# Writing the parts of q and k once and copying them into seven slots at the load, with a new order of work

## The diff under test

There are seven slots where there were six, so that the parts stand in a regular pattern: q holds parts 0 and 1 alternately in slots 0 to 5, k holds parts 0, 1, 2 twice, and slot 6 pairs part 2 of q with part 0 of k. The contraction goes from 48 to 56 rows. For batches 1 to 7 each part of q and k is written to memory once, by three DMAs of 128 KB, and three pairs of loads copy it into its slots. Batch 0 keeps its images with copies, but ScalarE now issues its loads of k rows. The order of the work on every engine and the assignment of banks are new throughout; only the beginnings are shown.

```diff
-TERMS = 6
+TERMS = 7
...
+Q_SLOTS = (slice(0, 6, 2), slice(1, 6, 2), slice(6, 7))
+K_SLOTS = (slice(0, 7, 3), slice(1, 5, 3), slice(2, 6, 3))
+MAIN = 6 * HD
...
-            def image(b, j, part):
-                sp.wait_ge((p1_done, p2_done)[part], b)
-                slots = (Q_SLOTS, K_SLOTS)[j][part]
-                sp.dma_start(z_self[b][j].rearrange("s p c -> p s c")[:, slots, :],
-                             qk_parts[:, b % 2, j, part:part + 1, :].to_broadcast([P, SLOTS_OF_PART[part], S])).then_inc(z_out[b % 2][j], 16)
+            def image(b, part):
+                sp.wait_ge((p1_done, p2_done, p3_done)[part], b)
+                sp.dma_start(z_parts[b][:, 0, part, :, :].rearrange("j p c -> p j c"), qk_parts[:, b % 2, :, part, :]
+                             ).then_inc(z_out[b % 2][part], 16)
...
             def load_q(b):
-                sp.wait_ge(z_out[b % 2][0], images_out(b))
-                if b:
-                    sp.wait_ge(z_third_out[b % 2], thirds_out(b))
+                for part in range(2):
+                    sp.wait_ge(z_out[b % 2][part], images_out(b))
                 if b >= BUFS:
                     sp.wait_ge(*made(last_exponents(b - BUFS), b - BUFS))
+                parts = z_parts[b][0, :, 0:2, :, :].rearrange("o s (r a i) c -> o (s r) a (i c)", r=HD, a=2)
                 for a in range(2):
-                    sp.dma_start(q_rows[HALF * a:HALF * a + SROWS, b % BUFS, :, :],
-                                 z_self[b][0].rearrange("s (r a i) c -> (s r) a i c", r=HD, a=2)[:, a, :, :]).then_inc(q_in[b % BUFS], 16)
+                    sp.dma_start(q_rows[HALF * a:HALF * a + MAIN, b % BUFS, :, :],
+                                 parts[:, :, a, :].to_broadcast([3, 2 * HD, PER_HALF * S])).then_inc(q_in[b % BUFS], 16)
...
+            def load_tail(b):
...
+                ends = z_parts[b].rearrange("j o s p c -> (j o s) p c")[2:4, :, :].rearrange("n (r a i) c -> r n a (i c)", r=HD, a=2)
+                for a in range(2):
+                    sp.dma_start(qk_rows[HALF * a + MAIN:HALF * a + SROWS, b % BUFS, :, :, :], ends[:, :, a, :]
+                                 ).then_inc(tail_in[b % BUFS], 16)
...
+            load_wk()
             load_wq()
-            load_wk()
             load_xT(1)
             load_rope()
+            load_other_xT()
             load_ctxT()
-            load_cross()
-            load_other_xT()
             swap(1)
             first_image_q(0, 0)
+            load_cross()
             first_image_q(0, 1)
             first_image_q(0, 2)
-            load_k(0)
-            load_q(0)
+            first_load_q()
             swap(2)
...
             warm_up()
+            first_proj(0, 1)
+            v_proj(0)
             first_proj(0, 0)
             qk_proj(1)
-            first_proj(0, 1)
-            v_proj(0)
+            v_proj(7)
+            qk_proj(2)
...
+            def first_load_k():
+                act.wait_ge(z_first_out[1], 48)
+                act.wait_ge(k_ones, 1)
+                for a in range(2):
+                    nc.scalar.dma_start(k_rows[HALF * a:HALF * a + SROWS, 0, :, :],
+                                        z_first[1].rearrange("s (r a i) c -> (s r) a i c", r=HD, a=2)[:, a, :, :]).then_inc(k_in[0], 16)
...
+            clear_v()
+            clear_k()
             clear_kx()
-            clear_k()
-            clear_v()
-            clear_qx()
             rope_cosine(1)
```

More of the change, by code:

```diff
@@ L98, in rounds, with tails_in @@
     return sum(e % BUFS == b % BUFS and len(GROUPS[e]) > k for e in range(b + 1))
-Q_SLOTS = (slice(0, 3), slice(3, 6, 2), slice(4, 5))
-K_SLOTS = (slice(2, 5), slice(1, 6, 4), slice(0, 1))
-SLOTS_OF_PART = (3, 2, 1)
+Q_SLOTS = (slice(0, 6, 2), slice(1, 6, 2), slice(6, 7))
+K_SLOTS = (slice(0, 7, 3), slice(1, 5, 3), slice(2, 6, 3))
+SLOTS_OF_PART = ((3, 3, 1), (3, 2, 2))
+MAIN = 6 * HD
 def images_out(b):
-    return 32 * (b // 2 + 1) + (16 if b % 2 == 0 else 0)
-def thirds_out(b):
     return 16 * ((b + 1) // 2)
+def tails_in(b):
+    return 32 * sum(n % BUFS == b % BUFS for n in range(1, b + 1))
 USES = (
[22 rows of a table removed]
[22 rows of a table added]
 )
@@ L184, in sems @@
             return [sem(f"{name}{j}") for j in range(n)]
-        z_self = [nc.dram_tensor(f"z_self{b}", [2, TERMS, P, S], BF16, kind="Internal").ap() for b in range(B)]
+        z_first = nc.dram_tensor("z_first", [2, TERMS, P, S], BF16, kind="Internal").ap()
+        z_parts = [None] + [nc.dram_tensor(f"z_parts{b}", [2, 1, 3, P, S], BF16, kind="Internal").ap() for b in range(1, B)]
         z_qx = [nc.dram_tensor(f"z_qx{b}", [3, P, S], F32, kind="Internal").ap() for b in range(B)]
@@ L308, in build @@
         p1_done, r1_done, p2_done, p3_done = (sem(n) for n in ("p1_done", "r1_done", "p2_done", "p3_done"))
-        z_out, z_third_out = [sems(f"z{b}_out", 2) for b in range(2)], sems("z_third_out", 2)
-        q_in, k_in = sems("q_in", BUFS), sems("k_in", BUFS)
+        z_first_out, z_out = sems("z_first_out", 2), [sems(f"z{b}_out", 3) for b in range(2)]
+        q_in, k_in, tail_in = sems("q_in", BUFS), sems("k_in", BUFS), sems("tail_in", BUFS)
         aux_in = [sems(f"aux{k}_in", max(len(groups) for groups in GROUPS)) for k in range(BUFS)]
@@ L377, in image_third @@
[L377 to L380, removed]
+                sp.dma_start(z_first[0].rearrange("s p c -> p s c")[:, Q_SLOTS[part], :],
+                             qk_parts[:, b, 0, part:part + 1, :].to_broadcast([P, SLOTS_OF_PART[0][part], S])).then_inc(z_first_out[0], 16)
@@ L394, in load_k @@
-                if b:
-                    sp.wait_ge(z_third_out[b % 2], thirds_out(b))
+                for part in range(3):
+                    sp.wait_ge(z_out[b % 2][part], images_out(b))
                 sp.wait_ge(k_ones, 1)
@@ L501, in _ @@
-            image(2, 1, 1)
-            image_third(2)
+            image(2, 0)
+            image(2, 1)
+            load_x(1)
+            image(2, 2)
+            load_q(2)
             aux_other(0, 0)
             load_k(2)
-            load_q(2)
-            image(3, 0, 0)
-            image(3, 1, 0)
+            load_tail(2)
+            load_x(2)
             swap(4)
-            image(3, 1, 1)
-            image_third(3)
-            image(3, 0, 1)
+            load_x(0)
+            image(3, 1)
@@ L512, in _ @@
+            image(3, 0)
+            image(3, 2)
             aux_other(1, 0)
[L513 to L529 removed]
+            load_dense()
@@ L530, in _ @@
+            load_q(3)
+            load_k(3)
+            load_tail(3)
+            image(4, 0)
+            kx_image()
+            image(4, 1)
+            swap(5)
+            aux_other(2, 0)
+            image(4, 2)
+            load_q(4)
+            load_tail(4)
+            load_k(4)
+            image(5, 0)
+            load_kx(0)
+            image(5, 1)
+            other_kx_heads()
+            swap(6)
+            aux_other(3, 0)
             qx_image_high(0)
-            image(5, 0, 1)
@@ L532, in _ @@
-            aux_other(3, 0)
             qx_image_low(0)
-            image(5, 1, 1)
-            image_third(5)
+            load_q(5)
+            image(5, 2)
             load_qx(0)
-            image(5, 1, 0)
+            load_x(3)
+            load_kx(1)
+            load_k(5)
+            load_tail(5)
             swap(7)
[L539 to L544, removed]
+            qx_image_high(1)
@@ L545, in _ @@
             aux_other(4, 0)
+            qx_image_low(1)
             xaux(0)
-            qx_image_high(1)
-            image(6, 1, 1)
-            qx_image_low(1)
-            image(6, 0, 1)
-            image_third(6)
+            image(6, 0)
+            image(6, 2)
+            image(6, 1)
             load_qx(1)
+            load_q(6)
+            load_tail(6)
             load_k(6)
-            load_q(6)
-            image(7, 0, 0)
             load_kx(2)
-            load_x(2)
+            qx_image_low(2)
@@ L926, in _ @@
             max_transposes(1, 0)
-            max_scores(2, 1, 0)
-            max_scores(2, 2, 0)
-            exp_scores(0, 1, 1)
-            pv(0, 0)
-            max_scores(2, 2, 1)
-            max_scores(2, 0, 1)
-            pv(0, 1)
-            max_scores(2, 1, 1)
+            max_scores(2, 1, 1)
+            exp_scores(0, 0, 1)
+            max_scores(2, 3, 1)
+            pv(0, 3)
+            exp_scores(0, 1, 1)
+            max_scores(2, 2, 0)
+            max_scores(2, 0, 1)
+            pv(0, 0)
@@ L945, in _ @@
-            v_proj(6)
+            max_scores(3, 3, 0)
+            exp_scores(1, 3, 1)
+            pv(1, 0)
             max_transposes(2, 0)
             exp_scores(1, 2, 0)
-            max_scores(3, 2, 1)
-            pv(1, 0)
-            exp_scores(1, 2, 1)
-            max_scores(3, 1, 1)
+            max_scores(3, 3, 1)
+            max_scores(3, 2, 0)
             pv(1, 1)
             exp_scores(1, 3, 0)
-            max_scores(3, 2, 0)
+            max_scores(3, 0, 0)
```

(461 more changed lines are left out.)

475 lines of the change are left out of this document (203 added, 272 removed), and 44 rows, old and new, of the table USES.

## The program it belongs to

```python
x = _layernorm(x + _L0_attn_ref(x, ...))                     # self-attention
x = _layernorm(x + _L0_xattn_ref(x, ctx_1024, ctx_1024, ...)) # cross-attention, 64 keys, masked
x = _layernorm(x + _L0_ffn_ref(x, W1, b1, W2, b2))           # relu, 512 inner columns

def _L0_attn_ref(...):
    q, k, v = hidden @ Wq + bq, hidden @ Wk + bk, hidden @ Wv + bv   # split in 16 heads
    q = q * cos_pos + _rotate_half_interleaved(q) * sin_pos          # k likewise
    scores = einsum('bhqd,bhkd->bhqk', q, k) / sqrt(HD)
    return einsum('bhqk,bhkd->bhqd', softmax(scores), v)
```

## The kernel as it stood

| what | value |
|---|---|
| median of 2 runs | 213.84 us |
| the profiled execution: its own time, its span | 214.04 us, 212.1 us |
| TensorE busy | 193.4 us (91%) |
| VectorE busy | 159.8 us (75%) |
| ScalarE, GpSimd busy | 133.1 us (63%), 113.8 us (54%) |
| VectorE maxima of self-attention (L1601) | 64 of 1212 ns, 74.8 us busy |
| TensorE maxima scores (L665), exponent scores (L689) | 303 and 287 ns a matmul |
| DMA packets | 28465, of them 23694 under 2 KB; 28.68 MB |
| stores `z_self<-qk_parts` on the SyncE queue | 15 of 192 KB (4.3 us to landing), 22 of 128 KB (2.9 us) |
| loads `k_rows<-z_self`, `q_rows<-z_self` | 16 each of 192 KB, 3.8 and 4.3 us to landing |

### Profiler output for the unedited kernel

The page is one execution under the profiler, slowest core; times in us unless marked ns, Lnnn a source line. Parts: engine busy times, 40 slices in busy tenths (PEclk is TensorE's granted clock), DMA queues, the critical chain, the costliest instruction groups (busy, mean ns, idle before and its releaser), DMA issues.

```text
span 212.1 us, 5551 instructions
## 1 busy us (share of the span) xinstructions
PE 193.4 (91%) x1854; PEld 132.5 (62%) x1854; DVE 159.8 (75%) x340; ACT 133.1 (63%) x230; POOL 113.8 (54%) x161
## 2 busy tenths in 40 slices
PE   7989486999898889999998999999999999999991
PEld 5768252234444346466576765877768799888990
DVE  1274699999889999998996899852854578467844
ACT  2145562937769788589676948989757825655350
POOL 9969996975887985885021215250225413034513
PEclk9999757579699999999999999999999999999999
DMA  6957995939955699389764301253202341000011
GB/s 159 349 162 202 240 231 145 252 102 206 332 159 133 159 282 222 99 207 192 216 164 112 96 10 39 52 153 110 77 6 86 101 148 44 6 29 25 0 53 49
DMA packets 28465, 28.68 MB, mean 135 GB/s; under 512 B 5774, under 2 KB 23694, under 8 KB 28438
## 3 DMA queue, kind: packets, MB, share of 16 engines
q1 hardware_dynamic: 27115, 27.51, 48.5%
q10 hardware_dynamic: 1323, 0.82, 1.3%
HBM read 14.72 MB, written 11.27 MB: 123 GB/s over the span
## 4 chain that ended last, share of the span: by engine, by line
PE 58%; DMA 9%; DVE 9%; issue 3%; ACT 2%; SPq 2%; POOL 1%; POOLq 0%; DVEq 0%; ACTq 0%
PE banks L704 10%; PE banks L852 7%; DVE max_parts L1601 6%; PE banks L863 6%; PE banks L689 5%; PE banks L790 4%; PE banks L791 4%; DMA qx_slots<-maxx_stage 3%; PE banks L804 3%; PE banks L665 3%; PE banks L766 3%; PE banks L769 3%; DMA q_rows<-z_self 2%; PE banks L832 2%; DMA z_qx<-qx_parts 2%
## 5 line engine op out<-in xcount | busy, mean ns | idle before, releaser
L1601 DVE TENSOR_REDUCE max_parts<-banks 128x4 f32<-128x1024 f32 x64 | 74.8, 1212 | 6.3 <-PE banks L665 6.0
L1284 ACT ACTIVATE probs<-banks 128x1024 f32<-128x1024 f32 x64 | 63.4, 1029 | 14.6 <-PE banks L689 13.6
L2008 POOL TENSOR_TENSOR rstd<-mean_var,minus_half 128x2 f32<-128x2 f32 x23 | 16.1, 701 | 43.0 <-DVE mean_var L1635 42.9
L704 PE MATMUL banks<-probs,v_ones 128*32 128x256 f32 x512 | 34.2, 394 | 0.0
L665 PE MATMUL banks<-k_rows,q_rows 48*128 48x256 bf16 x256 | 26.6, 303 | 5.9 <-DMA q_rows<-z_self 3.5
L689 PE MATMUL banks<-q_rows,k_rows 51*128 51x256 bf16 x256 | 24.7, 287 | 3.0 <-DVE max_parts L1601 1.3
L1596 DVE TENSOR_REDUCE maxx_parts<-banks 128x16 f32<-128x1024 f32 x16 | 19.2, 1219 | 6.9 <-PE banks L769 6.7
L665 PEld LDWEIGHTS banks<-k_rows,q_rows 48*128 48x128 bf16 x256 | 10.2, 99 | 19.6 <-issue 12.6
L704 PEld LDWEIGHTS banks<-probs,v_ones 128*32 128x32 f32 x512 | 14.2, 112 | 13.0 <-issue 5.8
L689 PEld LDWEIGHTS banks<-q_rows,k_rows 51*128 51x128 bf16 x256 | 9.9, 95 | 15.0 <-issue 13.4
L1327 ACT ACTIVATE probsx<-banks 128x1024 f32<-128x1024 f32 x16 | 16.0, 1028 | 4.7 <-PE banks L791 4.5
(11 more groups left out here) (125 smaller groups left out, 369.6 us busy)
## 6 DMA issues: line engine op xcount, KB each, us to landing
k_rows<-z_self SPq DMA_DIRECT2D x16, 192.0 KB, 3.8
q_rows<-z_self SPq DMA_DIRECT2D x16, 192.0 KB, 4.3
qx_slots<-z_qx SPq DMA_DIRECT2D x8, 384.0 KB, 3.5
z_self<-qk_parts SPq DMA_DIRECT2D x15, 192.0 KB, 4.3
z_self<-qk_parts SPq DMA_DIRECT2D x22, 128.0 KB, 2.9
z_qx<-qx_parts SPq DMA_DIRECT2D x8, 256.0 KB, 3.1
qk_swapped<-qk SPq DMA_DIRECT2D x14, 128.0 KB, 4.2
xT_sb<-x SPq DMA_DIRECT2D x4, 256.0 KB, 4.1
```

The source lines that it names most:

```text
L704: mm = pe.matmul(misc(use, b)[STRIP * h:STRIP * (h + 1), 0:S], v_ones[:, b % 2, kt, HQ * g + h, cell], probs[:, g, h, kt, :], start=(g % 2 ...
L1284: ins = nc.scalar.activation(probs[:, g, e:HQ:2, :, :].rearrange("p a t s -> p a (t s)"), score(use, b).rearrange("p (a c) -> p a c", a=2) ...
L1601: ins = nc.vector.tensor_reduce(out, score(use, b).rearrange("p (a e k) -> p a e k", a=2, k=S), AX.X, ALU.max)
L2008: nc.gpsimd.tensor_tensor(rstd[:, k, :], mean_var[:, k, :, 1], minus_half[:], ALU.pow).then_inc(rstd_done[n], 1)
```

## Expected

VectorE's maxima were taken to bound the kernel from 22.69 to about 115 us, then TensorE. 213.8 us less 2 us at the start and 2 us for stores, loads and gaps gave 209.8 us, range 205.5 to 214.2 us.

## On the chip

Change in run time: +40.2%.

The changed kernel took 299.83 us (median of 11 runs, 295.93 to 303.03), and the kernel before 214.84 us (10 runs). The ratio, taken from the fast runs of both kernels alone, is 1.402, with a 95% interval of 1.393 to 1.412. The profiled execution has a span of 297.1 us, against 212.1 us.

A forecast was written before the change was run, and what follows sets the result against it.

The forecast's parts named there:

- landings should shorten: Stores and row loads: with fewer bytes written and DMA 0.91 busy from 22 to 34 us, loads should land sooner.
- the stretch that was to gain: 22 to 34 us, where DMA was 0.91 busy before the change and landings were expected to shorten; no separate size.
- The way to the other side: TensorE waits on a bank or three-way loads, 0.7 us more for each of seven batches: 215 us; slower by over 2%: 0.09.
- The gain at the start: Before the first score: 1.5 us from an earlier second projection, 0.5 us from k's rows on ScalarE's queue and later cross weights.
- The gain by the new order: Loads ahead of the swap at 50 us: about half of a 4.78 us q load back; 2 us together with idle gaps.

## Afterwards

### Why the prediction was wrong

The prediction was 209.8 us, faster by about 2%. The kernel came out 1.40 times slower, at 299.83 us.

**The main cause.** The loads that copy parts into slots have the number of copies as their slowest dimension, 3 for q and 2 for k, and so they ran on 3 and 2 of the 16 DMA engines where the old loads of 48 rows ran on 16. The landings on a load's semaphore show it: 16 before, 4 and 3 in the changed kernel. By the Trainium skill ("DMA: Bandwidth & Descriptors", section "Why a DMA increments its semaphore by 16 and not by 1") that is one for each engine and, where they are fewer than 16, one for the count that the issuing sequencer adds. A load of 192 KB on the chain of waits took about 15 us in place of 4.8 us, partly behind the other narrow loads of its batch, and TensorE waited 61.2 us for rows, in seven waits, in place of 3.5 us. This was shown from both sides. With the copying loads cut into one DMA per copy, and nothing else changed, the kernel took 226.89 us and TensorE waited 7.7 us for rows. With loads on two engines put into the old kernel, which has neither copying loads nor the new order, it went from 213.74 to 310.46 us (one run). With full stores and loads of 56 rows put back under the new order, the kernel took 224.0 us: so some 75 us of the 85 us of loss are the narrow loads, and about 11 us are not.

**The step that failed: "landings should shorten".** The prediction counted bytes, packets and issues: 768 KB written a batch became 384 KB, and the issues stayed at nine. Those counts came true (28465 packets became 23103). But time to landing doesn't follow from them unless the DMA keeps its width. The sum had no term for how many engines a load uses, and the shape `[3, 2 * HD, PER_HALF * S]` in the diff was the place to read it. The DMA share of the stretch that was to gain, 22 to 34 us, did fall, from 0.91 to 0.41. That was not relief: between 61 and 62.5 us, with every compute engine standing still, the share was 0.13, or 2.1 of 16 DMA engines.

**The way to the other side was the right place at the wrong size.** The prediction named, as the strongest way to a loss, waits of TensorE on a bank or on the three-way loads, at 0.7 us a batch, and laid them to the new order. Waits on these loads were 8.7 us a batch (61.2 over 7), and their cause was the width of the loads, which it did not name.

**What followed from the waits.** TensorE's granted clock, 1.00 in full speed stretches, was 0.50 from 60 to 63 us, the lower of its two levels (1.2 against 2.4 GHz), after it had stood waiting. Its busy time grew by 12.4 us with the same 1854 matmuls: the product with v went from 394 to 458 ns a matmul. With the copying loads cut into one DMA per copy it was 193.7 us against 193.4 us before, so this part too went away with the waits. Other DMAs suffered as well: the stores of parts took 9.1 us to landing in the changed kernel, and 3.2 us once the loads were cut. That they queue behind the loads on the same few engines is argued from this and from the loads of 64 KB that landed only behind the rows of k; no run isolates it.

**The gain at the start (2 us) did not come.** The prediction read in the profile before that the second projection of batch 0 ended at 10.09 us, and took 1.5 us off for bringing it forward, with 0.5 us for k's rows on ScalarE's queue and the later cross weights. It did end earlier, at 8.19 us. But the old order itself ended it at 7.76 us in the old kernel with loads on two engines: a pair of these matmuls took 1.06 us in the execution profiled before, and 0.59 us in the others. So the 1.5 us rest on the slow pace of one execution more than on the order. Behind the projection the new beginning was slower: the last store of q's parts took 3.9 us to landing, and 1.7 us before (3.7 to 4.1 us in the four kernels with the new beginning, 1.6 and 1.7 us in the two with the old one). Why is not shown. So the first score began at 23.92 us in the changed kernel, after 22.69 us before, and at 21.73, 22.17 and 22.76 us in the three other kernels with its beginning.

**The gain by the new order did not come either.** With the old kind of stores and loads under the new order, banks and seven slots, the kernel took 224.0 us, against 213.17 us before (ratio 1.042 to 1.057). The prediction wanted about half of a 4.78 us load of q back, since the loads of batch 3 moved ahead of a swap, and counted 2 us for this and the stores together. In this run the loads of batch 3 were issued from 51.53 us and had landed at 57.87 us, after 48.22 and 54.45 us before: they came later. TensorE waited 1.4 us for rows in place of 3.5 us, and lost more than that elsewhere. The expectation of this run, that the order costs next to nothing, was wrong. Which of order, banks or the extra slot, with its larger stores and loads, makes up these 11 us stays open. TensorE's own work does not: it was busy 193.7 us against 193.4 us. A matmul over 56 rows is no slower by itself: 301 ns with the copying loads cut, 303 ns over 48 rows before, as the prediction had it.

### What to carry to other kernels

Before a DMA is costed by its bytes and packets, read the slowest dimension of each side: here a copy count or a gap put in front of the rows made that dimension 3 or 2, and the DMA as narrow. The signs were a DMA share of 0.13 to 0.18 while every engine waited for a DMA, and loads that landed in 3 or 4 pieces in place of 16. Make copies by separate loads of whole rows, or leave them in the store, where 128 partitions are the slowest dimension (these stores landed in 16 pieces); and count the issues that this adds.

### What the runs showed of the hardware

- The width came out of the whole access pattern and not out of the rows written: 48 rows in one run of memory landed in 16 pieces, the same 48 rows with a gap in the middle of the source in 3. 24 rows gave 13 landings, 56 rows 15. The Trainium skill's rule in "DMA: Bandwidth & Descriptors", section "Why a DMA increments its semaphore by 16 and not by 1", gives 2, 12 and 14 engines for these, and the sequencer's count makes one more landing each; the traces agree.
- A DMA engine moved about 21 GB/s in these loads, an estimate: 44 GB/s over 0.13 of 16 engines, from 61 to 62.5 us of the changed kernel. The trace has a piece of 4096 bytes at 162 ns in the median from 60 to 63 us, which is 25 GB/s without the time between pieces.
- Reading the same rows of memory three times is not what cost 85 us: with the copying loads cut, the q loads of 64 KB still do so, and landed in 2.6 us. Whether it costs anything is not shown, since no run loads the same pieces without repetition.
